# A group norm at the end of a linear-attention scores loop: new order of its factors, values and output products

## The diff under test

- The spread of chunk 0's factors comes one step later (after step 13 for 12), and the three VectorE operations of its norm and its reciprocal (in two halves of columns) are each placed behind another score step.
- The variances of a half of chunk 1 are laid out on 128 partitions by 128 columns (four matmuls of 128 columns) where it was 64 partitions by 256 columns (two of 256); root, reciprocal and spread follow this layout.
- The spread of chunk 1's first half stands behind the last values, where it stood ahead of them.
- The square root's table is loaded by a one-column root placed after step 8.
- After the loop, TensorE's order is new: output products of chunk 0 stand around the last norm's matmuls, and both key and value products come after all output products. The first output products wait for chunk 0 alone. VectorE gates the second half ahead of the first residual.

```diff
-NORM_AFTER = {2: "var0", 4: "rs0", 6: "var1a", 8: "rs1a"}
+NORM_AFTER = {2: "var0", 5: "rs0", 6: "var1a", 9: "rs1a"}
...
-VALUE_BANK_STEPS = [...] + ["var1a", "var1b", "rs1a", "ctx0", "ctx1", "rs1b"]
+VALUE_BANK_STEPS = [...] + ["var1a", "var1b", "rs1a", "rs1b", "ctx0", "ctx1"]
...
-                def variances(o, quarters):
-                    for g in quarters:
-                        mm = pe.matmul(o[32 * g:32 * g + 32, 0:256], cv["heads"], sq[:, g * 256:(g + 1) * 256],
+                def variances(o, a, n):
+                    for g in range(4):
+                        mm = pe.matmul(o[32 * g:32 * g + 32, 0:n], cv["heads"], sq[:, a + g * n:a + (g + 1) * n],
                                        start=True, stop=True)
-                def spread(o, quarters):
-                    for i, g in enumerate(quarters):
-                        mm = pe.matmul(o[:, i * 256:(i + 1) * 256], cv[f"spread{g}"], rs, start=True, stop=True)
+                def spread(o, factors, n):
+                    for g in range(4):
+                        mm = pe.matmul(o[:, g * n:(g + 1) * n], cv[f"spread{g}"], factors, start=True, stop=True)
...
+                pe.wait_ge(yg_ready, b * 3 + 1)
+                output(0, 0)
+                half_norm("var1b", 1)
+                output(1, 0)
+                half_norm("rs1b", 1)
                 pe.wait_ge(yg_ready, b * 3 + 2)
-                output(0, 0)
                 output(0, 1).then_inc(fills(b, "o0"), 1)
-                half_norm("var1b", 1)
                 context(b)
-                output(1, 0)
-                key_or_value(b, "kx", "Wk")
-                half_norm("rs1b", 1)
-                key_or_value(b, "vx", "Wv")
                 pe.wait_ge(yg_ready, b * 3 + 3)
                 output(1, 1).then_inc(fills(b, "o1"), 1)
+                key_or_value(b, "kx", "Wk")
+                key_or_value(b, "vx", "Wv")
                 folded(b)
...
-                    act.activation(sd[rows, :], k[rows, 0:256], ACT.Sqrt, bias=eps[rows, :])
+                    act.activation(sd[:, h * P:(h + 1) * P], k[:, 0:P], ACT.Sqrt, bias=eps[:])
...
+                    if n == NT:
+                        act.activation(root[:], eps[:], ACT.Sqrt)
...
                     if n == NT + 3:
                         unit_is_drained(dve, b, "var0")
-                        dve.reciprocal(rs, sd).then_inc(rs_ready, 1)
+                        reciprocals(0)
                     if n == NT + 4:
+                        reciprocals(1).then_inc(rs_ready, 1)
+                    if n == NT + 5:
                         u = unit_is_full(dve, b, "rs0")
-                        gated(0, slice(0, S), u[:], drains(b, "rs0"))
+                        normalized(0, slice(0, S), u[:], drains(b, "rs0"))
+                    if n == NT + 6:
+                        dve.drain()
+                        affine(0, slice(0, S))
                     if n == NT + 7:
+                        dve.drain()
                         half_factors(0)
+                        gated(0, slice(0, S))
                 half_gated(0)
                 half_factors(1)
+                half_gated(1)
                 dve.wait_ge(rows_stored, b * 32 + 32)
                 residual(0)
-                half_gated(1)
                 norm_stats(xb, 0)
                 residual(1)
```

More of the change, by code:

```diff
@@ L77 @@
 TAIL_UNIT_STEPS = ["o0", "o1", "kx", "vx", "gx", "cx", "ox", "s0", "s1", "a0", "a1"]
-VALUE_BANK_STEPS = [f"y{c}{h}" for c in range(NC) for h in range(2)] + ["var1a", "var1b", "rs1a", "ctx0", "ctx1", "rs1b"]
+VALUE_BANK_STEPS = [f"y{c}{h}" for c in range(NC) for h in range(2)] + ["var1a", "var1b", "rs1a", "rs1b", "ctx0", "ctx1"]
 N_STEPS, M_STEPS, P_STEPS, Q_STEPS = ([f"{n}{i}" for i in range(4)] for n in "nmpq")
@@ L179, in attention @@
         eps = sb("eps", [P, 1])
+        root = sb("root", [P, 1])
         half_power = sb("half_power", [P, NT])
@@ L645, in half_norm @@
                     o = bank_is_free(pe, b, step)
-                    what, ready = (variances, sq_ready) if step[0] == "v" else (spread, rs_ready)
-                    pe.wait_ge(ready, b * 3 + h + 2)
-                    what(o, (2 * h, 2 * h + 1)).then_inc(bank_fills(b, step), 1)
+                    if step[0] == "v":
+                        pe.wait_ge(sq_ready, b * 3 + h + 2)
+                        mm = variances(o, 512 * h, P)
+                    else:
+                        pe.wait_ge(rs_ready, b * 3 + h + 2)
+                        mm = spread(o, rs[:, h * P:(h + 1) * P], P)
+                    mm.then_inc(bank_fills(b, step), 1)
                 for n in range(NC * NT + 2):
@@ L658, in batch @@
                         pe.wait_ge(sq_ready, b * 3 + 1)
-                        variances(o, range(4)).then_inc(fills(b, step), 1)
+                        variances(o, 0, 256).then_inc(fills(b, step), 1)
                     if step == "rs0":
@@ L662, in batch @@
                         pe.wait_ge(rs_ready, b * 3 + 1)
-                        spread(o, range(4)).then_inc(fills(b, step), 1)
+                        spread(o, rs, 256).then_inc(fills(b, step), 1)
                     if step in ("var1a", "rs1a"):
@@ L873, in deviations @@
                     step = ("var1a", "var1b")[h]
-                    rows = slice(64 * h, 64 * h + 64)
                     k = bank_is_full(act, b, step)
-                    act.activation(sd[rows, :], k[rows, 0:256], ACT.Sqrt, bias=eps[rows, :]).then_inc(bank_drains(b, step), 1)
+                    act.activation(sd[:, h * P:(h + 1) * P], k[:, 0:P], ACT.Sqrt, bias=eps[:]).then_inc(bank_drains(b, step), 1)
                 unit_is_drained(act, b, "r1")
@@ L1126, in batch, with reciprocals, half_factors, normalized @@
                 i.then_inc(state_ready, 1)
-                def gated(c, cols, factor, drained):
+                def reciprocals(h):
+                    return dve.reciprocal(rs[:, h * P:(h + 1) * P], sd[:, h * P:(h + 1) * P])
+                def half_factors(h):
+                    bank_is_drained(dve, b, ("var1a", "var1b")[h])
+                    reciprocals(h).then_inc(rs_ready, 1)
+                def normalized(c, cols, factor, drained):
                     dve.tensor_tensor(y[:, c, cols], y[:, c, cols], factor, ALU.mult).then_inc(drained, 1)
-                    dve.drain()
+                def affine(c, cols):
                     dve.tensor_scalar(y[:, c, cols], y[:, c, cols], vcol("ln_w", c), vcol("ln_b", c), ALU.mult, ALU.add)
-                    dve.drain()
+                def gated(c, cols):
                     dve.scalar_tensor_tensor(y[:, c, cols], y[:, c, cols], 0.5, silu[:, c, cols],
                                              ALU.mult, ALU.mult).then_inc(yg_ready, 1)
[L1138 to L1141, removed]
                 def half_gated(h):
-                    step = ("rs1a", "rs1b")[h]
-                    gated(1, slice(512 * h, 512 * h + 512), bank_is_full(dve, b, step)[:], bank_drains(b, step))
+                    step, cols = ("rs1a", "rs1b")[h], slice(512 * h, 512 * h + 512)
+                    normalized(1, cols, bank_is_full(dve, b, step)[:], bank_drains(b, step))
+                    dve.drain()
+                    affine(1, cols)
+                    dve.drain()
+                    gated(1, cols)
                 def residual(h):
```

## The computation

```python
A = jnp.where(lower, A_f, A_b)                       # scores of 16 heads of 16 columns
y = jnp.einsum('bhij,bhjk->bhik', A, v)              # values
yg = y.reshape(Bn * Tn, Hh, Kk)
mu = jnp.mean(yg, axis=-1, keepdims=True)
var = jnp.var(yg, axis=-1, keepdims=True)
yn = ((yg - mu) * jax.lax.rsqrt(var + eps)).reshape(Bn * Tn, Dn) * ln_w + ln_b
y = yn.reshape(Bn, Tn, Dn)
return y * g @ W_o.T                                 # output products
...
x = x + _L0_xattn_ref(_layernorm(x), ctx, ctx, mask, Wq, bq, Wk, bk, Wv, bv, Wo, bo)
```

## The kernel as it stood

| | |
|---|---|
| time, median of 3 | 1218.32 us (1217.48 to 1219.59) |
| the profiled execution: time, span | 1221.16 us, 1219.4 us |
| TensorE matmul busy | 986.6 us (81%) |
| TensorE weight load busy | 750.7 us (62%) |
| VectorE busy | 682.2 us (56%) |
| ScalarE busy | 507.8 us (42%) |
| GpSimd busy | 416.2 us (34%) |
| mean granted TensorE clock | 0.89 |

### Its profile

One profiled execution on the slowest core, in us unless ns is written; L12 is line 12 of the kernel. 1 busy time (PEld: TensorE's weight loads), 2 busy tenths in 40 slices (PEclk: granted clock), 3 DMA queues, 4 the chain that ended last, 5 costly groups with the idle time before them and its releaser, 6 DMA issues. The chain is left out here.

```text
span 1219.4 us, 20808 instructions
## 1 busy us (share of the span) xinstructions
PE 986.6 (81%) x8723; PEld 750.7 (62%) x8723; DVE 682.2 (56%) x1278; ACT 507.8 (42%) x662; POOL 416.2 (34%) x307
## 2 busy tenths in 40 slices
PE   4888787888787887877888876007999999999995
PEld 3445465635465535555535565005989989989985
DVE  5855568775668774568974564212434434444441
ACT  2256523148533147633247622014354354454450
POOL 2110011350011450011450010555778677677324
PEclk9887888799998787898888897558999999999998
DMA  6000011000021000010100002033245245145213
GB/s 210 1 1 2 2 61 50 21 1 3 2 61 67 4 1 3 2 61 32 39 1 2 2 22 70 1 91 109 54 94 135 42 102 134 41 105 130 27 18 35
DMA packets 48930, 55.92 MB, mean 46 GB/s; under 512 B 7633, under 2 KB 44486, under 8 KB 48710
## 3 DMA queue, kind: packets, MB, share of 16 engines
q1 hardware_dynamic: 32454, 37.67, 9.8%
q0 software_dynamic: 16384, 16.92, 8.3%
HBM read 36.49 MB, written 18.09 MB: 45 GB/s over the span
## 5 line engine op out<-in xcount | busy, mean ns | idle before, releaser
L1433 POOL DMA_INDIRECT out<-added,now_dest x64 | 133.7, 2089 | 69.1 <-DVE added L1575 53.2
L1459 PE MATMUL unit<-dn_hi,hid_hi 128*128 128x256 f32 x512 | 146.7, 286 | 0.0
L1461 PE MATMUL unit<-dn_hi,hid_lo 128*128 128x256 f32 x512 | 144.9, 283 | 0.0
L1460 PE MATMUL unit<-dn_lo,hid_hi 128*128 128x256 f32 x512 | 144.9, 283 | 0.0
L1592 DVE TENSOR_TENSOR hid_lo<-wide,hid_hi 128x1024 fp32r<-128x1024 f32 x64 | 78.3, 1225 | 106.0 <-ACT hid_hi L1526 106.0
L1525 ACT ACTIVATE wide<-unit 128x1024 f32<-128x1024 f32 x64 | 65.8, 1029 | 122.3 <-PE unit L1451 118.1
L1321 POOL MEMSET kf<- 128x1024 f32 x4 | 4.1, 1022 | 302.7 <-PE bank L626 302.7
L1449 PE MATMUL unit<-rows_hi,up_hi 128*128 128x512 f32 x256 | 101.0, 394 | 4.2 <-ACT hid_hi L1526 2.8
L429 PE MATMUL unit<-mixed,mat_t 128*128 128x512 f32 x192 | 95.8, 657 | 8.6 <-DVE kb L1108 4.4
L1450 PE MATMUL unit<-rows_lo,up_hi 128*128 128x512 f32 x256 | 100.7, 393 | 0.0
L1451 PE MATMUL unit<-rows_hi,up_lo 128*128 128x512 f32 x256 | 100.5, 393 | 0.0
(11 more groups left out here) (242 smaller groups left out, 2204.7 us busy)
## 6 DMA issues: line engine op xcount, KB each, us to landing
up_stage<-w_gate SPq DMA_DIRECT2D x8, 1024.0 KB, 5.8
dn_stage<-w_down SPq DMA_DIRECT2D x8, 1024.0 KB, 10.7
x_in<-x SPq DMA_DIRECT2D x4, 1024.0 KB, 5.3
out<-xb SPq DMA_DIRECT2D x4, 1024.0 KB, 4.5
tokens<-xn SPq DMA_DIRECT2D x4, 1024.0 KB, 4.5
decay<-mask SPq DMA_DIRECT2D x4, 616.0 KB, 4.2
q_wide<-mats SPq DMA_DIRECT2D x8, 256.0 KB, 6.5
out<-v_pad SPq DMA_DIRECT2D x1, 1024.0 KB, 7.4
```

Source lines behind the costliest of these rows:

```text
L1433: pool.indirect_dma_start(out, bass.IndirectOffsetOnAxis(now_dest[k][:, t:t + 1], 0), added[k][:, t, :], None, compute_op=ALU.add).then_in ...
L1459: pe.matmul(o, hi, dn_hi[k][:, f, :], start=f == 0 and t == 0, stop=False, skip_group_check=True)
L1460: pe.matmul(o, hi, dn_lo[k][:, f, :], start=False, stop=False, skip_group_check=True)
L1461: return pe.matmul(o, lo, dn_hi[k][:, f, :], start=False, stop=f == NF - 1, skip_group_check=True)
```

## Timing with the edit

Run time went down by 3.1%.

| | before | after |
|---|---|---|
| time, median | 1217.9 us (1212.1 to 1219.6, four runs) | 1178.06 us (1173.1 to 1187.7, four runs) |
| span of the profiled execution | 1219.4 us | 1171.3 us |
| mean granted TensorE clock in it | 0.89 | 0.911 |

The ratio is 0.9691, with a 95% interval of 0.9610 to 0.9771: 3.1% faster, 39.8 us by the medians. The runs after lie further apart (14.6 us) than those before. The profiled execution after is the fastest of its four, and the profiled one before (1221.16 us) is slower than all four in the table, so the 48.1 us between the two spans is more than the typical gain.

What follows compares the result with a forecast made beforehand. TensorE was taken to bound the stretch, idle only at four group-norm hand-offs; 6.2 us a batch plus 1 to 2 us for the clock, taken as 7.5 us, gives 30 us over four batches: 1188 us, between 1178 and 1198.

Steps and rivals of the forecast that it cites:

- The first output products start 2.9 us earlier: After the scores loop: two of four products need only the first chunk, so they start at about 151.0 instead of 153.96.
- The waits behind them, 3.0 us: Last norm beside output products: waits of 1.14 us, 1.32 us before folded keys and 0.6 us around context transposes should go.
- The square root's table load, 0.3 us: Before score step 12: loading the table earlier saves 0.3 us, or up to 2 us if the clock stays up.
- The sum of the waits, 6.2 us a batch: Root, first output products and last norm together: 0.3 + 2.9 + 3.0 = 6.2 us a batch.
- The clock, 1 to 2 us a batch: Added to the 6.2 us: 1 to 2 us more a batch where the denser TensorE keeps its clock.
- That the waits cause the low clock: Around the group norm: each TensorE wait is paid a second time by the low clock behind it; no separate size.

## Review

### Why the prediction was right, and what it had too small

The main cause of the measured gain, 1217.9 to 1178.06 us (ratio 0.9691, interval 0.9610 to 0.9771), is the new order of TensorE's work after the scores loop: output products now need only the chunk whose norm is done, and stand in the waits of the other chunk's norm. With the old order put back into the changed kernel, and with it VectorE's first residual ahead of its last gate, it took 1202.3 us (ratio 0.9853, interval 0.9823 to 0.9882), so the order is worth about half of the gain. In the same batch, both at full clock, the stretch that the change touches (from the score copy of step 8 to the first transposes behind the folded products) then took 49.5 us for 44.4 us. The rest of the gain is the shorter halves, and the low clock around the square root.

The prediction was 1188 us with a range of 1178 to 1198 us. The measured median lies at the lower edge of that range: the direction and the mechanism were right, one term was too small.

- **The first output products start 2.9 us earlier.** They did. From the last score copy to them it took 6.8 us before and 4.0 us after. With the old order put back it took 6.3 us, so most of this term is the order as well. The reciprocal was expected at 0.87 us on 128 columns and took 0.95 us, and the gate of chunk 0, expected at 1.23 us and ahead of them, took 1.16 us.
- **The waits behind them, 3.0 us.** These went too: from the first products to the next transposes took 19.3 us before in the two batches whose clock stayed up there, and 16.3 to 16.6 us after. The wait before the folded keys shrank from 1.32 to 0.69 us, not to zero as forecast. The order did this: put back, it brings back a wait of 1.14 us before the last output products and one of 1.66 us before the folded keys.
- **The square root's table load, 0.3 us.** The load of 1.28 us was moved, not removed. With the early root alone the time to step 12 fell by 0.5 us at full clock, and the kernel took 1215.8 us (ratio 0.9963, interval 0.9925 to 1.0). In the kernel before the load starts at 130.91 and the root at 132.20, so the switch took 1.29 us, and that is what there was to move. The Trainium skill, "ScalarE: Activation LUTs", section "What ACT_TABLE_LOAD costs", gives about 1283 ns for the load and 1380 ns for a drain with it. The trace agrees on the load (1.28 us), and not on the drain: between the load's end and the root no such time passes.
- **The sum of the waits, 6.2 us a batch.** The runs give 6.6 us: the kernel before with its waits filled by useless products, at full clock throughout, took 203.0 us for the four stretches, the changed kernel 176.6 us. Some 0.6 us of the 6.6 us is less TensorE busy time from the halves' new layout, which the sum did not have.
- **The clock, 1 to 2 us a batch: the step that was mis-sized.** The four stretches of the kernel before lost 217.7 - 203.0 = 14.7 us to the low clock in the profiled run, 3.7 us a batch. The changed kernel lost none there. The forecast took the low clock at the root for uncertain and left that on the output products standing; in the trace of the kernel before, 16 product instructions took 6.27 us that take 3.72 us at full clock. The 26.4 us without the clock and this 14.7 us are the 41.1 us by which the stretches shrank. By the medians the gain was 39.8 us.
- **That the waits cause the low clock** was assumed, and is shown for the kernel before. With useless products in three waits and no wait removed, it took 1205.0 us (ratio 0.9865, interval 0.9831 to 0.9898), and the granted clock in the stretches went from 0.88, 0.91, 0.94 and 0.94 to 1.00. These are the levels of 1.2 and 2.4 GHz, mixed by time: step 12's products took 1.24 us behind an idle wait and 0.71 us behind a filled one. The Trainium skill, "TensorE: Matmul & The Clock Gate", section "Part 1: The HAM clock gate", says that how busy TensorE has been recently decides between the two levels. The trace agrees, by the clock of 1.00 in all four filled stretches. But a wait does not bring the low clock each time: with all but the loop's part of the change, the same 2.68 us before step 12 were followed by 1.24 us for its products in one batch and by 0.71 us in three.

The loop's part (early table load, chunk 0's spread one step later, its vector work spread out) is worth little in waits: with everything but it, the kernel took 1190.6 us, and the stretch in a batch at full clock 44.5 us against 44.4 us. Its share is the clock at steps 12 and 13: without it the stretch took up to 47.4 us. Alone it takes the kernel only to a ratio of 0.9906 (0.9862 to 0.9951), and by the medians from 1221.68 to 1217.27 us. In the profiled run its four stretches were 9.5 us shorter, although the low clock then fell on the time behind the loop, where the waits were still there (30.3 us for 27.5 us up to the first output products); the code outside the stretches took 6.4 us more.

The halves of 128 columns are worth 1.9 to 2.0 us a batch at full clock. This overlaps with the order's 5.1 us: their sum of 7.0 us exceeds the 6.3 us that all of the change behind the loop gained at full clock (50.8 to 44.5 us in the first batch), as the shorter reciprocal must fit behind the products.

What stays open: what VectorE's new order is worth by itself, and when a wait of a given length brings the low clock. The attention outside the stretches ran 7.0 us shorter in the profiled run after the change, but over the eight profiled executions this code took 993.1 to 1008.1 us with the same work, so these 7.0 us need not come from the change. The changed kernel's own times span 14.6 us.

### What to carry to other kernels

When a chain across three engines (statistics, root, reciprocal, factor) stands between TensorE and its next work, split the work by what each part needs: products of the part already normed can stand in the waits of the part being normed. Count each TensorE wait of a microsecond or two by what follows as well. Here a change worth 6.6 us a batch at full clock brought another 3.7 us from faster matmuls. And remove the waits of a stretch together: with those of the loop gone and those behind it left, the low clock fell on the time behind the loop, 30.3 us for 27.5 us over four batches. Judge such a change by the stretch that it touches, as the rest of this kernel scatters by 15 us.

### What the hardware showed that was not expected

- Useless work made the kernel faster: 44 products more, 16.7 us less (1221.68 to 1205.0 us).
- Which batch is hit changes. In one execution of the kernel before, the same stretch ran at 0.88 to 0.94 of the full clock. The changed kernel with the old order ran it at 1.00 in its first batch and 0.97 in the others.
- The same wait had different consequences. In one execution of the changed kernel without its loop part, TensorE waited 2.68 us ahead of step 12 in all four batches, and the step's first products took 0.71 us in three of them and 1.24 us in one.
- VectorE's reciprocal takes its time by columns and not by elements: 64 partitions by 256 columns took 1.73 us, 128 by 256, twice the elements, 1.75 us, and 128 by 128 took 0.95 us.
